# ScalarE makes one of the six source one-hots of each turn of an edge-counting loop

## The chip, the cores and the metric

The kernel runs on 1 core of one Trainium2 chip. The metric is the device time of one launch in microseconds (us). Before the change it is 1877.79 us, the median of three runs that lie between 1873.97 and 1879.28 us.

## The reference, cut to what matters

The program is one layer of a graph network on 1250 nodes of 512 features: a graph attention over the edges, beside it a linear attention over all nodes, then a mixture of 32 experts. The change touches only how the edges are brought into the attention. In the reference that is done by gathers and segment sums over 41250 edges, sorted by their target `dst`:

```python
alpha = jnp.einsum('ehc,ehc->eh', q[dst], k[src]) / np.sqrt(OUT_DIM)
amax = jax.ops.segment_max(alpha, dst, num_segments=n)
ex = jnp.exp(alpha - amax[dst])
denom = jax.ops.segment_sum(ex, dst, num_segments=n)
msg = (ex / denom[dst])[:, :, None] * v[src]
agg = jax.ops.segment_sum(msg, dst, num_segments=n)
```

The kernel computes dense scores for all pairs of nodes instead, and weights each pair by how many edges run between the two. For that it needs the 1250 x 1250 matrix of edge counts.

## The kernel before, in words

The kernel is one program of stages, each of them a block in which every engine has an instruction stream of its own, and a barrier between two blocks: normalisation, the linear attention, the counting stage `stage_count` (L473 to L590), the folding of weights `stage_fold`, the attention, a tail, and the experts.

**Counting.** The source nodes are split in two halves ("sides") of 625 columns; a row of the count matrix is a pair (target node, side), so there are 2500 rows. They are made in 20 windows of 128 rows. An edge goes to TensorE as two one-hot rows: one says which of the window's 128 rows the edge belongs to (`c_dst_hot`), one says which of the 625 source columns (`c_src_hot`), and a matmul over 125 edges adds the product of the two to the window's counts in PSUM (`c_acc`). Edges come in blocks of 375, which are 3 steps of 125 edges (`SUB = 3`). Two blocks make a turn (`SETS = 2`): buffer set ("ring") 0 holds the first one and ring 1 the second one, and nothing else is doubled. So a turn has two target one-hots (one instruction each, 125 x 384) and six source one-hots (125 x 625 each).

**What sets the order.** Which blocks a window needs is data: earlier stages leave a first and a stop block for each window in `span_row`. Every engine that takes part runs `windows` (L499): it reads the two numbers of the window into registers (`span`, L494), does the window's first turn outside of a loop, reads the two numbers of the next window, and then runs the other turns in a `Fori` loop (L510), whose body is one turn. The loop exists once for each of the 20 windows, as they are unrolled.

- VectorE (`hot`, L544): waits on the semaphore `hot_used` until the ring's buffers are free (its target is the register `serial`), makes the target one-hot (L547) and three source one-hots (L549). Each of the three raises `hot_ready`.
- TensorE (`add`, L575): for each step waits for `hot_ready`, does two matmuls (313 and 312 columns, L579), and raises `hot_used`. At the end of a window two matmuls with zeros close the sums (L587) and raise `counted`. A window's sums go to one of two PSUM buffers, and `start` (L571) waits until ScalarE has copied the sums of the window two before (`copied`).
- ScalarE (L556): for each window waits for `counted`, and from the third window on for the store of the window two before (`stored`), and copies the sums in two instructions to `count_out` (L562), two buffers of uint16.
- SyncE (L516): first issues the loads of the weights of the stage after this one, and three large stores of zeros (L519 to L522); then, window by window, the store of the counts (L527).

## Time and profile before

| what | value |
|---|---|
| time of the runs | 1877.79 us (1873.97 to 1879.28) |
| time of the profiled execution | 1882.22 us |
| its span, first to last instruction | 1880.5 us |
| TensorE busy | 1638.9 us (87%) |
| VectorE busy | 1032.5 us (55%) |
| ScalarE busy | 485.4 us (26%) |
| mean granted TensorE clock | 0.944 of full speed |

A busy share is one of the whole span; the counting stage is only the stretch from about 208 to 411 us, and its limits are its own. The rows of the trace give start and duration of instructions, counted from the span's start; an engine name with a q at its end is that engine's sequencer, which handles registers, branches and waits and is not counted as busy.

### The profile page before, as it was taken

To read this page: it belongs to the slowest core of one execution; us is meant where nothing else is said; L and a number is where in the kernel's file an instruction comes from. 1 tells how busy PE (TensorE), PEld (TensorE's weight loads), DVE (VectorE), ACT (ScalarE), POOL (GpSimd) and SP (SyncE) were. 2 spreads that over 40 slices of the span, in tenths; PEclk is the share of its full clock that TensorE was granted. 3 is DMA by queue.
4 is the path that set the end of the run, shared out by engine and by line. 5 is a ranking of instruction groups with operands and counts; after the bars stand their busy time and mean duration, and the time that the engine had idled before them with its cause. 6 is when DMAs were issued, how large, how long until landed. Compare 5 with 4: busy or idle time off the path is not lost. (4 is left out here: it accounts for less than half of the span.)

```text
span 1880.5 us, 25703 instructions
## 1 busy us (share of the span) xinstructions
PE 1638.9 (87%) x8978; PEld 1348.0 (72%) x8978; DVE 1032.5 (55%) x2323; ACT 485.4 (26%) x876; POOL 187.0 (10%) x178
## 2 busy tenths in 40 slices
PE   4889668879999799999999999999998871899993
PEld 3777333338887589897899889897887761777772
DVE  7336769985553255445545545445566664555551
ACT  3122100013332122112212212112233321455551
POOL 0700000000000044400000000000001112111121
PEclk8989889989999899999999999999999985899997
DMA  5001540004442243312011111111112217799985
GB/s 151 1 0 34 202 167 21 15 18 168 167 167 90 65 126 98 89 52 80 24 46 53 51 57 42 42 46 35 64 34 68 67 38 264 253 335 327 325 252 126
DMA packets 100689, 200.29 MB, mean 107 GB/s; under 512 B 8617, under 2 KB 11433, under 8 KB 100565
## 3 DMA queue, kind: packets, MB, share of 16 engines
q1 hardware_dynamic: 75758, 150.53, 23.5%
q0 software_dynamic: 11472, 22.35, 5.4%
q10 hardware_dynamic: 13399, 26.64, 4.1%
q8 instruction: 34, 0.56, 0.1%
q14 instruction: 26, 0.21, 0.0%
HBM read 148.94 MB, written 55.65 MB: 109 GB/s over the span
## 5 line engine op out<-in xcount | busy, mean ns | idle before, releaser
L579 PE MATMUL c_acc<-c_src_hot,c_dst_hot 125*128 125x313 bf16 x852 | 146.1, 312 | 54.6 <-DVE c_src_hot L549 38.7
L579 PEld LDWEIGHTS c_acc<-c_src_hot,c_dst_hot 125*128 125x128 bf16 x852 | 65.6, 107 | 135.2 <-DVE c_src_hot L549 105.1
L549 DVE TENSOR_SCALAR c_src_hot<-g_side_no,g_col 125x625 bf16<-125x625 f16 x426 | 137.0, 379 | 0.0
L1565 ACT ACTIVATE a_score<-a_score,a_shift 125x1254 f32<-125x1254 f32 x40 | 53.8, 1345 | 303.7 <-DVE a_shift L1656 303.7
L2397 DVE TENSOR_TENSOR e_down_lo<-e_weights,e_down_hi 128x512 fp32r<-128x512 f32 x128 | 79.9, 687 | 88.9 <-ACT e_down_hi L2344 88.8
L2456 PEld LDWEIGHTS e_mid_bank<-e_rows_t,e_weights 128*128 128x128 f32 x1024 | 121.3, 195 | 8.7 <-ACT e_rows_t L2327 5.3
L2456 PE MATMUL e_mid_bank<-e_rows_t,e_weights 128*128 128x98 f32 x1024 | 120.9, 277 | 5.0 <-ACT e_rows_t L2327 5.0
L1760 PE MATMUL a_bank_c<-xnT_hi,a_query_w_hi 128*128 (+1 forms) x320 | 94.5, 295 | 9.9 <-DVE a_query_w_lo L1622 9.9
L1760 PE MATMUL a_bank_c<-xnT_lo,a_query_w_hi 128*128 (+1 forms) x320 | 92.5, 289 | 0.0
L1760 PE MATMUL a_bank_c<-xnT_hi,a_query_w_lo 128*128 (+1 forms) x320 | 92.2, 288 | 0.0
L1801 PE MATMUL a_bank_b<-a_value_hi,a_prob_t_hi 125*125 125x512 f32 x200 | 81.3, 406 | 0.0
L1801 PE MATMUL a_bank_a<-a_value_hi,a_prob_t_hi 125*125 125x512 f32 x200 | 81.1, 406 | 0.0
L1801 PE MATMUL a_bank_b<-a_value_lo,a_prob_t_hi 125*125 125x512 f32 x200 | 80.6, 403 | 0.0
L1801 PE MATMUL a_bank_b<-a_value_hi,a_prob_t_lo 125*125 125x512 f32 x200 | 80.1, 401 | 0.0
L1801 PE MATMUL a_bank_a<-a_value_lo,a_prob_t_hi 125*125 125x512 f32 x200 | 79.6, 398 | 0.0
L1801 PE MATMUL a_bank_a<-a_value_hi,a_prob_t_lo 125*125 125x512 f32 x200 | 79.5, 398 | 0.0
L547 DVE TENSOR_TENSOR c_dst_hot<-g_dst_no,g_code 125x384 bf16<-125x384 f16 x142 | 59.6, 420 | 26.1 <-PE c_acc L579 20.1
L1661 DVE SCALAR_TENSOR_TENSOR a_score<-a_count,a_score 125x1254 f32<-125x1254 uint16 x40 | 59.7, 1492 | 22.2 <-ACT a_score L1565 22.2
L1760 PEld LDWEIGHTS a_bank_c<-xnT_hi,a_query_w_hi 128*128 128x128 f32 x320 | 64.2, 201 | 10.3 <-DVE a_query_w_lo L1622 10.3
L2344 ACT ACTIVATE e_down_hi<-e_weights 128x512 fp32r<-128x512 f32 x128 | 69.6, 617 | 0.0
L1678 DVE SCALAR_TENSOR_TENSOR a_hold<-a_bank_b,a_inv_den,a_hold 125x512 f32<-125x512 f32 x18 | 13.5, 751 | 99.4 <-PE a_bank_b L1801 99.4
L839 DVE TENSOR_TENSOR f_turn_lo<-f_turn_bank,f_turn_hi 128x512 fp32r<-128x512 f32 x64 | 42.7, 689 | 43.2 <-ACT f_turn_hi L756 39.9
(399 smaller groups left out, 3864.7 us busy)
## 6 DMA issues: line engine op xcount, KB each, us to landing
e_weights<-in_L_ffn_W SPq DMA_DIRECT2D x64, 1024.0 KB, 9.8
a_count<-counts_dram SPq DMA_DIRECT2D x40, 305.2 KB
a_hold<-hidden_dram ACTq DMA_DIRECT2D x18, 500.0 KB
hidden_dram<-a_hold ACTq DMA_DIRECT2D x15, 500.0 KB
slots_in_dram<-c_zero_rows SPq DMA_DIRECT2D x1, 6296.5 KB
e_rows<-slots_in_dram SPq DMA_DIRECT2D x32, 196.8 KB
f_query_raw<-in_L_gnn_Wq SPq DMA_DIRECT2D x4, 1024.0 KB
f_key_raw<-in_L_gnn_Wk SPq DMA_DIRECT2D x4, 1024.0 KB, 8.0
```

The costliest lines, as they stand in the source:

```text
L547: dve.tensor_tensor(dst_hot[:, ring, :, :], edges.dst_no[:, w, :, :], codes, ALU.is_equal)
L549: dve.tensor_scalar(src_hot[:, ring, k, :], edges.side_no[:, :], edges.col[:, bass.ds(r * SUB + k, 1)], None, ALU.is_equal).then_inc(hot_r ...
L579: ins = pe.matmul(acc[w % 2][:, i, 0:cols.stop - cols.start], dst_hot[:, ring, :, k], src_hot[:, ring, k, cols], start=opens and k == 0, s ...
L839: dve.tensor_tensor(part[1][:, j, :], turn_bank[u % 2][:, :], part[0][:, j, :].bitcast(F32), ALU.subtract).then_inc(turn_ready, 1)
L1565: act.activation(score[t][:, :], score[t][:, :], ACT.Exp, bias=shift[:, t:t + 1], scale=SCALE).then_inc(exp_done, 1)
L1661: dve.scalar_tensor_tensor(score[t][:, :], count[t][:, :], 1.0, score[t][:, :], ALU.mult, ALU.mult, accum_out=den[:, t:t + 1]).then_inc(we ...
L1678: dve.scalar_tensor_tensor(held[:, t, :], bank[0:TOK, 0, :], inv_den[:, t:t + 1], held[:, t, :], ALU.mult, ALU.add).then_inc(added, 1)
L1760: ins = pe.matmul(half(bank_c, m), query_w[x][:, c, P * m:P * (m + 1)], xnT[y][:, c, bass.ds(g * GRP, GRP)], start=(c == 0 and n == 0), st ...
L1801: ins = pe.matmul(pair[t][0:TOK, 0, :], prob_t[x][:, s, TOK * t:TOK * (t + 1)], value[y][:, s, :], start=(s == 0 and n == 0), stop=(s == N ...
L2344: act.activation(down_t[k % 2][0][:, c, :], down[k][:, c, :], ACT.Copy).then_inc(down_hi, 1)
L2397: ins = dve.tensor_tensor(down_t[k % 2][1][:, c, :], down[k][:, c, :], down_t[k % 2][0][:, c, :].bitcast(F32), ALU.subtract)
L2456: ins = pe.matmul(mid_bank[k % 2][:, CAP * h:CAP * (h + 1)], up[k][:, c, P * h:P * (h + 1)], rows_t[k % 2][:, c, :], start=(c == 0), stop= ...
```

## The change

ScalarE now runs `windows` as well. In each turn it makes the last of the six source one-hots (ring 1, step 3) in two instructions: the distance of each column number from the edge's source column, by `Abs` with the column as bias, into a new buffer `c_apart`, and then the positive part of one minus that distance, by `Relu`, which is 1 where the distance is 0 and 0 elsewhere. VectorE leaves that one out. The one-hot has one buffer, as before. ScalarE waits for its own `Abs` before the `Relu`, for `hot_used` (all steps of the turn before) before it overwrites the one-hot, and for its own `Relu` before it goes on. TensorE waits for this step on a semaphore of its own, `act_hot_ready`. The copies of a window's sums move: those of window w-1 now come behind the first turn of window w, through a new argument `between`; the last window's copies come at the end.

```diff
@@ stage_count
+        apart = b.sb("c_apart", [TOK, SIDE], F16)
+        apart_ready = b.sem("c_apart_ready")
+        act_hot_ready = b.sem("c_act_hot_ready")
...
-        def windows(engine, start, block, end):
+        def windows(engine, start, block, end, between=lambda w: None):
...
                 if w + 1 < NW:
                     first, stop = span(engine, w + 1)
+                between(w)
                 with engine.Fori(now, until, SETS) as r:
...
-                for k in range(SUB):
+                for k in range(SUB - 1 if ring == SETS - 1 else SUB):
                     dve.tensor_scalar(src_hot[:, ring, k, :], edges.side_no[:, :], edges.col[:, bass.ds(r * SUB + k, 1)], None,
                                       ALU.is_equal).then_inc(hot_ready, 1)
...
         @block.scalar
         def _(act):
-            for w in range(NW):
+            used = act.alloc_register("c_act_used")
+            act.reg_mov(used, SETS * SUB)
+            turn = act.alloc_register("c_act_turn")
+            act.reg_mov(turn, 1)
+
+            def hot(w, r, ring, opens):
+                if ring < SETS - 1:
+                    return
+                act.activation(apart[:, :], edges.side_no[:, :], ACT.Abs, bias=edges.col[:, bass.ds(r * SUB + (SUB - 1), 1)],
+                               scale=-1.0).then_inc(apart_ready, 1)
+                act.wait_ge(apart_ready, turn)
+                act.wait_ge(hot_used, used)
+                act.activation(src_hot[:, ring, SUB - 1, :], apart[:, :], ACT.Relu, bias=1.0, scale=-1.0).then_inc(act_hot_ready, 1)
+                act.wait_ge(act_hot_ready, turn)
+                act.reg_add(used, used, SETS * SUB)
+                act.reg_add(turn, turn, 1)
+
+            def take(w):
+                if w < 0:
+                    return
                 act.wait_ge(counted, w + 1)
                 if w >= 2:
                     act.wait_ge(stored[w % 2], 16 * (w // 2))
...
+            windows(act, lambda w: None, hot, lambda w: None, lambda w: take(w - 1))
+            take(NW - 1)
...
                 for k in range(SUB):
-                    pe.wait_ge(hot_ready, serial)
+                    by_act = ring == SETS - 1 and k == SUB - 1
+                    if by_act:
+                        pe.wait_ge(act_hot_ready, turn)
+                    else:
+                        pe.wait_ge(hot_ready, serial)
```

## Rows read from the trace of the kernel before

**Rows 1.** Groups of instructions of the counting stage, 209.5 to 409 us

```profile
L549 DVE TENSOR_SCALAR c_src_hot<-g_side_no,g_col 125x625 bf16<-125x625 f16 x426 | 137.0, 379 | 0.0
```

**Rows 2.** Timeline of VectorE, 340 to 365 us: start, duration, what

```profile
354.99 0.42 DVE L547 TENSOR_TENSOR c_dst_hot<-g_dst_no,g_code 125x384 bf16<-125x384 f16 x1
...
356.58 0.43 DVE L547 TENSOR_TENSOR c_dst_hot<-g_dst_no,g_code 125x384 bf16<-125x384 f16 x1 [0.30 <-PE c_acc L579]
356.93 0.97 DVE L549 TENSOR_SCALAR c_src_hot<-g_side_no,g_col 125x625 bf16<-125x625 f16 x3
357.81 0.42 DVE L547 TENSOR_TENSOR c_dst_hot<-g_dst_no,g_code 125x384 bf16<-125x384 f16 x1
```

**Rows 3.** Timeline of ScalarE: copies of the sums of the last windows

```profile
272.90 0.76 ACT L562 ACTIVATE c_count_out<-c_acc 128x313 uint16<-128x313 f32 x2 [10.01 <-PE c_acc L587]
280.62 0.76 ACT L562 ACTIVATE c_count_out<-c_acc 128x313 uint16<-128x313 f32 x2 [6.96 <-PE c_acc L587]
290.76 0.76 ACT L562 ACTIVATE c_count_out<-c_acc 128x313 uint16<-128x313 f32 x2 [9.38 <-PE c_acc L587]
...
403.24 0.76 ACT L562 ACTIVATE c_count_out<-c_acc 128x313 uint16<-128x313 f32 x2 [9.73 <-PE c_acc L587]
408.10 0.76 ACT L562 ACTIVATE c_count_out<-c_acc 128x313 uint16<-128x313 f32 x2 [4.10 <-PE c_acc L587]
```

**Rows 4.** Groups of ScalarE over the span: busy, mean ns | idle before

```profile
L2344 ACT ACTIVATE e_down_hi<-e_weights 128x512 fp32r<-128x512 f32 x128 | 69.6, 617 | 0.0
L1565 ACT ACTIVATE a_score<-a_score,a_shift 125x1254 f32<-125x1254 f32 x40 | 53.8, 1345 | 303.7 <-DVE a_shift L1656 303.7
...
L1157 ACT ACT_TABLE_LOAD x10 | 12.8, 1283 | 5.0 <-PEq L1383 4.4 <-issue 0.5
...
L2123 ACT ACTIVATE m_query<-m_query,m_scale 125x512 f32<-125x512 f32 x10 | 7.2, 723 | 7.1 <-DVE m_query L2140 7.1
```

**Rows 5.** Timeline of VectorE: two dependent instructions

```profile
205.24 0.17 DVE L117 TENSOR_TENSOR m_out_scratch<-m_out_scratch,m_out_root_in 125x10 f32<-125x10 f32 x1
205.44 0.17 DVE L118 TENSOR_SCALAR m_out_scratch<-m_out_scratch 125x10 f32<-125x10 f32 x1
```

**Rows 6.** Line L2375, ScalarE's sequencer in a loop: ns min/median/max, starts

```profile
L2375 ACTq FUSED_REGOPS  x6: 50/50/50, 1640.1 to 1793.2; - x6
L2375 ACTq ALU_OP  x6: 35/35/35, 1670.5 to 1823.7; - x6
L2375 ACTq COMPARE_BRANCH  x6: 40/45/50, 1670.5 to 1823.7; - x6
```

**Rows 7.** Lines L495 and L510, sequencers at a window's start, 343 to 348 us

```profile
L495 DVEq TENSOR_LOAD <-g_span_row x1: 315/315/315, 344.9 to 344.9; - x1
L495 PEldq TENSOR_LOAD <-g_span_row x1: 336/336/336, 346.3 to 346.3; - x1
...
L510 DVEq MOVE  x2: 36/36/36, 346.3 to 347.8; - x2
...
L510 PEldq FUSED_REGOPS  x1: 78/78/78, 347.6 to 347.6; - x1
```

**Rows 8.** Timeline of all engines about the stall, 248 to 275 us

```profile
250.77 0.43 PE L587 MATMUL c_acc<-c_zeros 125*128 125x313 bf16 x2
261.49 1.41 ACT L562 ACTIVATE c_count_out<-c_acc 128x313 uint16<-128x313 f32 x4 [31.15 <-DMA counts_dram<-c_count_out]
262.30 5.19 PEld L579 LDWEIGHTS c_acc<-c_src_hot,c_dst_hot 125*128 125x128 bf16 x24 [11.43 <-ACT c_count_out L562]
272.84 0.67 PEld L579 LDWEIGHTS c_acc<-c_src_hot,c_dst_hot 125*128 125x128 bf16 x6 [0.30 <-issue]
```

**Rows 9.** Timeline of TensorE's weight loads at the stage's start

```profile
210.85 2.45 PEld L579 LDWEIGHTS c_acc<-c_src_hot,c_dst_hot 125*128 125x128 bf16 x10 [0.15 <-DVE c_src_hot L549]
```

**Rows 10.** Busy time in stretches; the granted clock stands behind POOL

```profile
253.00:266.70 13.70, 4.39 (x17) 2.54 (x18) 2.23 (x7) 1.41 (x4) 0.00 (x0) 0.50 0.42 134
...
280.00:400.00 120.00, 96.63 (x591) 43.58 (x588) 115.37 (x377) 9.85 (x26) 0.00 (x0) 1.00 0.05 18
```

More of the change, by code:

```diff
@@ L568, in _ @@
             pe.reg_mov(serial, 1)
+            turn = pe.alloc_register("c_pe_turn")
+            pe.reg_mov(turn, 1)
             pe.wait_ge(consts, 1)
@@ L581, in add @@
                     ins.then_inc(hot_used, 1)
-                    pe.reg_add(serial, serial, 1)
+                    if by_act:
+                        pe.reg_add(turn, turn, 1)
+                    else:
+                        pe.reg_add(serial, serial, 1)
             def end(w):
```

## The prediction, made before the change was run

> **What bounds the kernel now.** I read the groups of instructions of the counting stage first, for the durations; then the timeline of VectorE, for the distance between its instructions, which is shorter than their durations; then the copies on ScalarE, which mark the windows' ends; then the sequencers' lines; last the stretch of the stall. From 280 to 400 us VectorE is busy for 115.4 of 120 us and ScalarE for 9.9 [rows 10], so in this stage VectorE paces and ScalarE has room, on average. The distances tell what an instruction is worth: three source one-hots take 0.97 us at 0.38 each, so one costs 0.29 of VectorE's time; block to block is 1.22 us [rows 1, 2], a turn 2.43 us. At a window's start VectorE loses a little: 1.59 us to the next block in place of 1.22, for its sequencer reads the next window's numbers then, in another window from 344.9 to 346.3 [rows 2, 7]. There are 426 source one-hots, so 71 turns [rows 1]. The last 15 windows end at 272.90 to 408.10 us [rows 3]: nine last 10.1 to 10.5 us (4 turns), five 7.7 to 8.0 (3 turns), one 4.9 (2 turns); that is 53 turns in 135.2 us, 38 of them inside loops. Before them is a stall: the third window's copies wait until 261.49 us for the first window's store, and TensorE, which had closed the fourth window by 251.2 and was up against two full PSUM buffers, resumes at 262.3 [rows 8].
>
> **VectorE's part, removed.** One one-hot of 0.29 us in each turn: a loop turn falls from 2.43 to 2.14. In a window's first turn it is worth about 0.13, since there the sequencer's reading, 1.4 us on TensorE [rows 7], is what is late, and leaving out one instruction only spares its issue (the 35 to 50 ns of a step, two or three times over) [rows 6]. If VectorE stayed the pace, the last 15 windows would gain 38 x 0.29 + 15 x 0.13 = 13.0 us.
>
> **ScalarE's loop turn, added.** All of it is one dependent chain, as each step waits for the one before.
> - Abs, 625 columns with a column as bias. Nearest rows: 512 columns with a per-partition operand 723 ns, 1254 with one 1345, so 0.84 ns per column [rows 4], and 0.82 us. Without that operand (617 for 512) it is 0.71, the lower bound. The Trainium skill ("ScalarE: Activation LUTs", What ACT_TABLE_LOAD costs) gives (N+335)/1.2 ns for a pointer bias, an estimate of 0.80 us here; by it the sum would be some 2 us less.
> - Relu: its bias is the constant 1.0; 0.71 to 0.82 by the same rows, I take 0.82, as for Abs.
> - Abs to Relu: a dependent pair on VectorE shows 0.03 us between end and start [rows 5], and a second wait is one more instruction of the sequencer, whose steps are 0.04 to 0.05 long [rows 6]. I take 0.15, bounds 0.05 and 0.20.
> - Relu to the next Abs: the wait, two register additions, the loop's addition, the branch and the address of the bias follow on each other, none ahead. Their durations are 35 to 50 ns each [rows 6], five or six of them up to 0.25 us, and as much again between them: 0.45, bounds 0.25 and 0.60.
> In sum 2.24 us, bounds 1.7 and 2.44. It was to hide behind 2.14; it does not, by a little. Below 2.14 VectorE is the pace, so a loop turn costs 2.14 to 2.44.
>
> **ScalarE's first turn of a window, added and moved.** Here the chain grows: Abs 0.82, 0.15, Relu 0.82, then 0.20 for the wait and the additions; then the two numbers of the next window, 1.4 us from TensorE's first load at 346.3 to 347.7 [rows 7]; then the copies of the window before, 0.76 us [rows 3], with 0.15 for their two waits. The next Abs is queued behind all of it. Sum 4.30 us, bounds 3.75 (the short ends of the terms) and 4.60. While it lasts TensorE has no sixth one-hot and VectorE, whose ring-1 buffers are not freed, stops too: the one-hot has a single buffer, so nothing can be made ahead in the calm turns. The last window reads no numbers (-1.4).
>
> **The last 15 windows.** 15 x 4.30 + 38 x 2.24 - 1.4 = 148.2 us against 135.2: +13.0 us. With the low bounds 15 x 3.75 + 38 x 2.14 - 1.4 = 136.2, +1.0; with the high ones 160.3, +25.1.
>
> **The stall, made longer.** The third window's copies stood behind nothing but themselves. Now they stand in ScalarE's stream ahead of the loop of the fourth window. Until 261.49 the wait holds, for it hangs on the store queue, which nothing here moves. So the fourth window, which was closed at 251.2 in its shadow, has its three loop turns left when the wait ends. After it: copies 0.76, Abs, gap and Relu 1.79, to 264.0. TensorE then runs at the lower of its two levels (0.50 until 266.7 before, 4.4 us after it resumed) [rows 8, 10], where a step takes (2.45 - 0.13) / 4 = 0.58 us against (0.67 - 0.13) / 2 = 0.27 at full clock [rows 8, 9]: sixth step to 264.6, next turn 6 x 0.58 to 268.1, the last at 2.24 to 270.3. The fifth window takes 4.30 + 3 x 2.24 = 11.0, to 281.3, against 272.9: +8.4 us, bounds 6.5 and 10. ScalarE reaches the wait some 15 us before 261.49 even when slowed, so the first three windows cost nothing.
>
> **TensorE** loses nothing by its own new waits: at full clock six steps are 1.6 us of 2.24. The barrier's end follows the last copies, as now. No DMA is added; that of each window's counts is issued one turn later, beside some 5% of DMA load. I price that at nothing: the stores of later windows are needed two windows on. If that cover went, as in the stall, it would be one wait.
>
> **Sum.** 13.0 + 8.4 = +21.4 us. The profiled execution took 1882.2 us for a span of 1880.5, so 1903.6; it lies 4.4 us above the median of the runs, from which the forecast is 1899. Everything behind the stage moves as a whole.
>
> **The rule against the change.** A one-hot costs VectorE 0.29 us and ScalarE 1.64 in two passes [rows 2, 4]. The Trainium skill ("ScalarE: Activation LUTs", Rules for kernel authors) says to do relu and plain arithmetic on VectorE, up to about 3x faster per element in 16 bits. The rows agree with it, though by itself it would only matter once ScalarE is late.
>
> **Rivals.**
> A, the forecast, 0.60: ScalarE paces, the clock holds outside of the stall. Own range 1885 to 1913 (+7.5 and +35).
> B, the clock falls as well, 0.20. A first turn of 4.3 us gives TensorE 1.6 us of work. From 280 to 400 us, with TensorE busy 96.6 of 120 us, the full level held; after it had stopped in the stall, the low one was granted [rows 10]. The new windows, 4 x 1.6 us of work in 11.0, lie between, and no row says on which side. A turn at that level takes TensorE 6 x 0.58 = 3.5 us, 1.2 over ScalarE's 2.24. One such turn in each of 15 windows: +18, 1917; two in each, 1935. For it: the idle stretches come every 9 to 11 us. Against: much of a slow turn hides while ScalarE makes its next pair.
> C, faster: VectorE stays the pace, 0.08. Its place is the first turn: it decides if everything that ScalarE does between one Relu and the next, numbers and copies included, fits into VectorE's first turn, 2 x 1.22 + 0.37 - 0.13 = 2.7 us. Then -13.0, and the stall's tail at +7: -6, 1872. For it speaks ScalarE's idle share, against it the 1.4 us of reading and the 0.76 of copies on top of 1.8.
> D, the reading of the numbers is hidden, 0.09: ScalarE's sequencer runs ahead while Abs and Relu are still being worked on. Then a first turn is 2.9, the 15 windows 15 x 2.9 + 38 x 2.24 = 128.6, -6.6, with +7 from the stall 0: 1878. Against it: the wait for its own Relu stands ahead of the reading, and VectorE's reading began only at 344.9, not earlier in its work [rows 7]. The Trainium skill ("Advanced Engine Details and Errata", Sequencer Loop) says that "Other engine instructions can be read & queued while ucode executes", which is what D would need.
> E, a function table is loaded at each use and the change does not do what it says, 0.03: a load takes 1.28 us [rows 4], two in each of 71 turns +182 us. The Trainium skill ("ScalarE: Activation LUTs", Table sets) has relu and abs in every set, by which E falls away; no Abs is in this trace.
>
> **How the numbers follow.** About 0.3% (5.6 us) is what a measurement of this kernel can tell from no change. C gives most of faster; D and the edge of C are within; A, B and E are slower. Likeliest 1899. The range 1879 to 1930 holds A, D's upper part and B but for two low turns in every window.
>
> **What would show it.** 71 Abs and 71 Relu of 0.8 us; loop turns of 2.2 to 2.3 us; windows of 11.0 and 8.8 us instead of 10.1 and 7.7; TensorE's idle put down to ScalarE's one-hot, most of it at window starts; VectorE busy less, waiting for TensorE; the third window's copies still near 261.5, with three turns of the fourth window behind them. Wrong: windows under 10 us (C or D), clock at 0.50 after 285 us (B), table loads in the stage (E), or a release of the wait at another time.

## The result, and the profile after

The changed kernel takes 1872.97 us, the median of 20 runs (1865.14 to 1878.19); the kernel before, beside it, 1880.16 us, the median of 20, of which one took 2155.86 us and the others 1870.61 to 1887.84. The ratio is 0.9961, with a 95% interval of 0.9945 to 0.9976: the change makes the kernel faster by 0.4%, some 7 us. The forecast was 1899 us and slower, its range began at 1879: it missed in size and in sign.

The profiled execution of the changed kernel has a span of 1868.9 us against 1880.5, at nearly the same clock over the whole (0.946 and 0.944). From here on three marks cut the span: the stage runs from VectorE's first target one-hot to the start of the last copy, and inside it the fifth window's end (the first matmul on `c_zeros` of that window) divides the part with the stall from the 15 windows behind it.

| | before | after | difference |
|---|---|---|---|
| stage begins at | 209.8 us | 205.0 us | -4.8 |
| from there to the fifth window's end | 62.7 | 68.0 | +5.3 |
| last 15 windows, end to end | 135.2 | 125.1 | -10.1 |
| stage in all | 198.6 | 193.9 | -4.7 |
| from the stage's end to the end of the span | 1472.1 | 1470.0 | -2.1 |

The first line isn't the change's: in the profiles of this study the stage begins anywhere between 203.6 and 213.6 us, and nothing ahead of it was altered. The last line is small beside what single profiles show there: the 14 of this study lie between 1467.1 and 1474.0 us. But they fall into two groups. The four kernels in which VectorE makes all six one-hots lie at 1472.1 to 1474.0, the ten others at 1467.1 to 1470.4. No run shows why, so it stays open whether 2 to 4 us behind the stage belong to the change. (The launch is shorter by 7 us, the stage by 4.7.) What the change does in the stage is in the two middle rows, and the forecast for these was +8.4 and +13.0. The marks that end the part with the stall, before and after:

```profile
272.44 0.43 PE L587 MATMUL c_acc<-c_zeros 125*128 125x313 bf16 x2
```

```profile
273.06 0.43 PE L622 MATMUL c_acc<-c_zeros 125*128 125x313 bf16 x2
```

The groups of instructions of the counting stage, 205 to 412 us (after the bar: busy time, mean ns of one; then the idle time ahead of them with what ended it, where `issue` means that the engine waited for nothing that the profile shows):

```profile
L611 PE MATMUL c_acc<-c_src_hot,c_dst_hot 125*128 125x313 bf16 x426 | 128.9, 318 | 53.1 <-DVE c_src_hot L553 33.5 <-ACT c_src_hot L573 18.1
...
L553 DVE TENSOR_SCALAR c_src_hot<-g_side_no,g_col 125x625 bf16<-125x625 f16 x355 | 117.0, 384 | 0.0
...
L551 DVE TENSOR_TENSOR c_dst_hot<-g_dst_no,g_code 125x384 bf16<-125x384 f16 x142 | 60.0, 422 | 42.0 <-PE c_acc L611 34.0 <-issue 8.0
L569 ACT ACTIVATE c_apart<-g_side_no,g_col 125x625 f16<-125x625 f16 x71 | 58.3, 821 | 25.0 <-ACT c_src_hot L573 18.8 <-issue 6.2
L573 ACT ACTIVATE c_src_hot<-c_apart 125x625 bf16<-125x625 f16 x71 | 51.4, 724 | 5.6 <-PE c_acc L611 3.4
L585 ACT ACTIVATE c_count_out<-c_acc 128x313 uint16<-128x313 f32 x20 | 8.7, 435 | 46.2 <-DMA counts_dram<-c_count_out 22.4 <-issue 22.2 <-PE c_acc L622 1.4
```

VectorE makes 355 source one-hots instead of 426 [rows 1], and ScalarE has 71 Abs of 821 ns and 71 Relu of only 724. TensorE's 18.1 us of waiting for ScalarE are one wait, in the stall. In the calm windows behind it there is none. That is seen in the waits between 280 and 400 us (engine, line, what it waited for; us in total, times, the longest), of which these are all:

```profile
PEld c_acc L611 <- DVE c_src_hot L553: 59.3, 184, 1.4
PE c_acc L611 <- DVE c_src_hot L553: 16.4, 37, 1.1
ACT c_count_out L585 <- issue: 16.2, 13, 1.2
ACT c_apart L569 <- ACT c_src_hot L573: 13.3, 36, 0.4
DVE c_dst_hot L551 <- PE c_acc L611: 9.9, 13, 1.1
ACT c_count_out L585 <- PE c_acc L622: 1.4, 1, 1.4
ACT c_src_hot L573 <- PE c_acc L611: 0.3, 1, 0.3
ACT c_count_out L585 <- ACT c_src_hot L573: 0.2, 1, 0.2
```

No line has TensorE waiting for `ACT c_src_hot`. VectorE waits for TensorE 13 times, once a window. The stretches (busy time of each engine with the count of its instructions; behind POOL the granted clock, the DMA share and GB/s) show VectorE at 107.7 of 120 us and ScalarE at 86.8, which were 115.4 and 9.9 [rows 10]; the clock holds its full level of 2.4 GHz, and in the stall stands at the lower one, 1.2, as before:

```profile
237.60:261.50 23.90, 5.79 (x23) 3.01 (x23) 3.93 (x13) 4.54 (x7) 0.00 (x0) 0.50 0.62 213
...
280.00:400.00 120.00, 101.27 (x634) 50.40 (x632) 107.66 (x350) 86.75 (x130) 0.00 (x0) 1.00 0.06 20
```

The timeline of ScalarE (start, duration, what, idle time before it), first the stall, then one whole window of four turns, 279.80 to 289.11:

```profile
232.95 0.72 ACT L573 ACTIVATE c_src_hot<-c_apart 125x625 bf16<-125x625 f16 x1
256.07 0.76 ACT L585 ACTIVATE c_count_out<-c_acc 128x313 uint16<-128x313 f32 x2 [22.39 <-DMA counts_dram<-c_count_out]
...
279.80 0.82 ACT L569 ACTIVATE c_apart<-g_side_no,g_col 125x625 f16<-125x625 f16 x1 [0.31 <-ACT c_src_hot L573]
280.65 0.72 ACT L573 ACTIVATE c_src_hot<-c_apart 125x625 bf16<-125x625 f16 x1
282.62 0.76 ACT L585 ACTIVATE c_count_out<-c_acc 128x313 uint16<-128x313 f32 x2 [1.25 <-issue]
283.26 0.82 ACT L569 ACTIVATE c_apart<-g_side_no,g_col 125x625 f16<-125x625 f16 x1
284.12 0.72 ACT L573 ACTIVATE c_src_hot<-c_apart 125x625 bf16<-125x625 f16 x1
285.25 0.82 ACT L569 ACTIVATE c_apart<-g_side_no,g_col 125x625 f16<-125x625 f16 x1 [0.41 <-ACT c_src_hot L573]
286.10 0.72 ACT L573 ACTIVATE c_src_hot<-c_apart 125x625 bf16<-125x625 f16 x1
287.23 0.82 ACT L569 ACTIVATE c_apart<-g_side_no,g_col 125x625 f16<-125x625 f16 x1 [0.41 <-ACT c_src_hot L573]
288.08 0.72 ACT L573 ACTIVATE c_src_hot<-c_apart 125x625 bf16<-125x625 f16 x1
289.11 0.82 ACT L569 ACTIVATE c_apart<-g_side_no,g_col 125x625 f16<-125x625 f16 x1 [0.31 <-ACT c_src_hot L573]
```

Read the distances between the Abs. The first turn is 283.26 - 279.80 = 3.46 us: Abs 0.82, a gap of 0.03, Relu 0.72, then 1.25 in which the sequencer reads the next window's numbers and passes the two waits of the copies, and 0.64 from the copies' start to the next Abs. The loop turns are 1.99, 1.98 and, out of the loop into the next window, 1.88 us. So ScalarE needs 3.46 + 1.99 + 1.98 + 1.88 = 9.31 us for a window of four turns. The stall is also here: the third window's copies wait 22.4 us for the first window's store, as they did before [rows 8], but now ScalarE's one-hots of the fourth window stand behind them. From the moment of the release to the fifth window's end it takes 272.44 - 261.49 = 10.95 us before and 273.06 - 256.07 = 16.99 after. This stretch is called the tail of the stall from here on.

VectorE at the same place, one window later:

```profile
289.29 0.98 DVE L553 TENSOR_SCALAR c_src_hot<-g_side_no,g_col 125x625 bf16<-125x625 f16 x3
290.16 0.43 DVE L551 TENSOR_TENSOR c_dst_hot<-g_dst_no,g_code 125x384 bf16<-125x384 f16 x1
290.50 0.69 DVE L553 TENSOR_SCALAR c_src_hot<-g_side_no,g_col 125x625 bf16<-125x625 f16 x2
291.92 0.43 DVE L551 TENSOR_TENSOR c_dst_hot<-g_dst_no,g_code 125x384 bf16<-125x384 f16 x1 [0.74 <-PE c_acc L611]
```

A block of three one-hots takes 1.21 us, one of two 0.92, so a turn 2.13. The block of two at the window's start takes 291.92 - 290.16 = 1.76: a pause of 0.84 us, where before it was 1.59 against 1.22, that is 0.37 [rows 2]. The view puts the idle time down to a matmul, but the sequencer's rows show that another thing comes last:

```profile
L498 DVEq TENSOR_LOAD <-g_span_row x2: 300/306/311, 281.0 to 290.3; - x2
```

and, from the line of the loop (L514), the step that follows the reading:

```profile
L514 DVEq FUSED_REGOPS  x2: 98/98/98, 282.2 to 291.6; - x2
```

(ns min/median/max, first and last start.) VectorE's reading begins at 290.3 (this is the first of the two numbers) and has ended by 291.6. Only then can the sequencer come to the next block's wait. VectorE's windows of four turns are 4 x 2.13 + 0.84 = 9.36 us, and that is what the trace shows from end to end. The two engines are level: 9.36 and 9.31 us.

### The profile page after: what moved, and what is told of

It is laid out like the page before. It is cut to its first block and busy times, and to the rows that moved or that the text cites. A ratio compares the mean times of both kernels' runs of the same rounds, so it can differ in the third digit from the quotient of the medians.

```text
span 1868.9 us, 26110 instructions
## 1 busy us (share of the span) xinstructions
PE 1629.5 (87%) x8978; PEld 1347.6 (72%) x8978; DVE 1010.5 (54%) x2252; ACT 592.7 (32%) x1018; POOL 186.5 (10%) x178
## 5 line engine op out<-in xcount | busy, mean ns | idle before, releaser
L611 PEld LDWEIGHTS c_acc<-c_src_hot,c_dst_hot 125*128 125x128 bf16 x852 | 71.0, 108 | 125.0 <-DVE c_src_hot L553 90.8
L553 DVE TENSOR_SCALAR c_src_hot<-g_side_no,g_col 125x625 bf16<-125x625 f16 x355 | 117.0, 384 | 0.0
L569 ACT ACTIVATE c_apart<-g_side_no,g_col 125x625 f16<-125x625 f16 x71 | 58.3, 821 | 25.0 <-ACT c_src_hot L573 18.8
```

The lines of the kernel that those rows point to most:

```text
L553: dve.tensor_scalar(src_hot[:, ring, k, :], edges.side_no[:, :], edges.col[:, bass.ds(r * SUB + k, 1)], None, ALU.is_equal).then_inc(hot_r ...
L569: act.activation(apart[:, :], edges.side_no[:, :], ACT.Abs, bias=edges.col[:, bass.ds(r * SUB + (SUB - 1), 1)], scale=-1.0).then_inc(apart ...
L611: ins = pe.matmul(acc[w % 2][:, i, 0:cols.stop - cols.start], dst_hot[:, ring, :, k], src_hot[:, ring, k, cols], start=opens and k == 0, s ...
```

## The experiments

The theory after the comparison has three parts. (1) In the calm windows ScalarE's side (9.31 us) and the side of VectorE and TensorE (9.36) are level, so neither would gain anything alone. (2) What the change loses it loses in the stall, because the copies were moved into ScalarE's stream ahead of a loop that TensorE needs. (3) VectorE's pause at a window's start is what keeps the gain at 10 us instead of the 13 of the forecast. The rivals: ScalarE paces alone (the forecast's mechanism with smaller numbers); the stall is as long without the moved copies; the pause is TensorE's doing. The measurements of all kernels together, each from its own profile (us) and against the kernel before timed on the same chip:

| kernel | ratio, 95% interval | stage | to the fifth window's end | last 15 windows |
|---|---|---|---|---|
| before | | 198.6 | 62.7 | 135.2 |
| after | 0.9961 [0.9945, 0.9976] | 193.9 | 68.0 | 125.1 |
| light_act | 0.9965 [0.9946, 0.9983] | 190.1 | 64.1 | 125.2 |
| light_dve | 0.9964 [0.9944, 0.9985] | 190.1 | 64.9 | 124.5 |
| heavy_act | 1.0022 [1.0001, 1.0043] | 205.3 | 71.5 | 133.0 |
| step_mid | 0.9974 [0.9960, 0.9989] | 195.7 | 70.1 | 124.9 |
| before_six | 0.9952 [0.9934, 0.9970] | 189.4 | 53.4 | 135.2 |
| after_six | 0.9889 [0.9852, 0.9926] | 175.0 | 49.0 | 125.2 |
| before_early | 0.9967 [0.9946, 0.9988] | 190.8 | 60.9 | 129.1 |
| after_early | 0.9917 [0.9884, 0.9949] | 186.2 | 67.7 | 117.7 |
| before_both | 0.9904 [0.9869, 0.9939] | 179.6 | 49.6 | 129.1 |
| both | 0.9794 [0.9761, 0.9827] | 167.5 | 48.7 | 118.0 |
| five_steps | 0.9920 [0.9887, 0.9954] | 189.1 | 60.7 | 127.6 |
| take_first | 1.0103 [1.0069, 1.0138] | 217.0 | 71.3 | 144.9 |

In the kernels that keep the stall, the column to the fifth window's end also moves with the moment at which the first window's store lands. Counted from the stage's start that is 51.7 us before and 51.0 after, but 47.6 in light_act, 48.1 in light_dve and 54.4 in heavy_act. The tail behind it varies less (16.99 us after, 16.5, 16.8 and 17.2 in these three, 18.2 in step_mid), and the last 15 windows don't depend on it.

### ScalarE made lighter: light_act

Abs and Relu work on 313 of the 625 columns; the others of that one-hot stay zero, so those edges aren't counted.

```diff
-act.activation(apart[:, :], edges.side_no[:, :], ACT.Abs, ...
+act.activation(apart[:, 0:313], edges.side_no[:, 0:313], ACT.Abs, ...
-act.activation(src_hot[:, ring, SUB - 1, :], apart[:, :], ACT.Relu, ...
+act.activation(src_hot[:, ring, SUB - 1, 0:313], apart[:, 0:313], ACT.Relu, ...
```

> Abs and Relu work on 313 of 625 columns, so ScalarE's chain is about 0.5 us shorter in each turn; the other columns of the one-hot stay zero, so the counts are not complete. Theory 1 (VectorE and ScalarE run at nearly the same pace, VectorE 9.36 and 7.23 us for a window of 4 and 3 turns, ScalarE 9.31 and 7.34): windows stay at 9.1 to 9.4 and 7.1 to 7.3 us, ScalarE now waits for TensorE's steps, and the stage gains under 2 us. Theory 2 (ScalarE alone paces): windows fall to about 8.5 us or to whatever VectorE can do with its first turn hidden, and the stage gains 5 us or more.

The two instructions take 561 and 464 ns. The last 15 windows take 125.2 us against 125.1, and ScalarE waits where it did not (two of the waits between 280 and 400 us):

```profile
PEld c_acc L616 <- DVE c_src_hot L557: 59.1, 183, 1.4
ACT c_src_hot L578 <- PE c_acc L616: 27.1, 36, 1.1
```

So half a microsecond less per turn on ScalarE brings nothing in the calm windows: VectorE and TensorE alone need 125.2. The stage as a whole is 3.8 us shorter than in the changed kernel, more than the 2 that were expected, but 3.4 of that is the earlier landing of the store (47.6 for 51.0), which is not the edit's.

### VectorE made lighter: light_dve

One of VectorE's five source one-hots of a turn is made on 312 of 625 columns (the others stay zero, those edges aren't counted).

```diff
+n = SIDE if k or ring else 312
-dve.tensor_scalar(src_hot[:, ring, k, :], edges.side_no[:, :], edges.col[...
+dve.tensor_scalar(src_hot[:, ring, k, 0:n], edges.side_no[:, 0:n], edges.col[...
```

> VectorE makes one of its five source one-hots on 312 of 625 columns, some 0.13 us less in each turn; the rest stays zero, so the counts are not complete. Theory 1: windows of 3 turns stay at 7.3 us and those of 4 fall by at most 0.1, because ScalarE's chain of 7.34 and 9.31 us is right behind. Theory 2: no change at all. Theory 3 (VectorE alone paces): windows fall by 0.13 a turn, to 8.85 and 6.85, and the stage gains 8 us.

VectorE's block of three is shorter by 0.08 us (1.13 for 1.21), not by 0.13. If VectorE alone paced, 53 turns would gain 4 us; they gain 0.6. The last 15 windows take 124.5 us. That is what ScalarE's own stream adds up to: 15 x 3.46 + 23 x 1.98 + 15 x 1.88 - 1.1 for the last window, which reads nothing, = 124.5. Now TensorE's waits for ScalarE appear (two of the waits between 280 and 400 us), and it is they that show that ScalarE holds this kernel:

```profile
PEld c_acc L616 <- ACT c_src_hot L578: 7.0, 23, 0.5
PE c_acc L616 <- ACT c_src_hot L578: 0.5, 3, 0.2
```

Each side alone gives what both give together, within 0.7 us: part (1) stands, and "ScalarE paces alone" falls.

### ScalarE made heavier: heavy_act

A copy of 128 columns into an unused tile, once a turn, ahead of Abs.

```diff
+spare = b.sb("c_spare", [TOK, SIDE], F16)
...
+act.activation(spare[:, 0:128], edges.side_no[:, 0:128], ACT.Copy)
 act.activation(apart[:, :], edges.side_no[:, :], ACT.Abs, ...
```

> One small copy of 128 columns more on ScalarE in each turn, ahead of the Abs, some 0.2 us of its chain. Theories 1 and 2: all of it is paid, windows of 4 turns go from 9.3 to about 10.1 us, and the stage is 71 x 0.2 = 14 us longer, so about +0.75% against the changed kernel and +0.4% against the kernel before. Theory 3: no change.

The copy takes 310 ns but lengthens a turn less than the 0.2 us that were expected: the loop turn is 2.12 us (+0.14) and the first turn 3.64 (+0.18), for Abs starts 0.20 to 0.22 us behind the copy's start, and the gap behind Relu is shorter (0.34 for 0.41). The last 15 windows grow by 7.9 us to 133.0 (53 turns at 0.14 to 0.18 are 7.4 to 9.5), the windows to 9.88 and 7.76 us. The stage grows by 11.4 us instead of 14; 3.3 of them are the later landing of the store. There is no slack left on ScalarE: from here on what is added to a turn is paid. By that, an estimate: had ScalarE's turns been as long as forecast, 0.26 us more in each loop turn and 0.84 in each first turn, the last 15 windows would have been some 22 us longer and the change slower.

### The sixth step made the fifth: step_mid

TensorE takes ScalarE's one-hot as the second of the ring's three steps, not as the last.

```diff
-for k in range(SUB):
+for k in ((0, SUB - 1, 1) if ring == SETS - 1 else range(SUB)):
```

> TensorE takes ScalarE's step second in ring 1 instead of last, so that VectorE's last one-hot is TensorE's last step. If VectorE's stall of 0.84 us at a window's start (0.38 before the change) comes from its sequencer being released one TensorE step later, the stall falls by 0.2 to 0.3 us and windows of 4 turns last 9.1 us as far as VectorE goes; under theory 1 ScalarE's 9.31 then holds them at 9.3. If the stall has another cause, it stays 0.84.

It missed. The pause of VectorE at a window's start is 0.79 us instead of 0.82 to 0.84, not shorter by 0.2 or more, and the last 15 windows take 124.9 us. So the order of the steps isn't the lever.

### No stall, with and without the change: before_six and after_six

Six buffers for the counts instead of two, in either kernel, so that no copy waits for a store in the stall. The store semaphores and SyncE's stores are changed in the same way, which the cut leaves out.

```diff
-count_out = [b.sb(f"c_count_out{i}", [P, SIDE], U16) for i in range(2)]
+count_out = [b.sb(f"c_count_out{i}", [P, SIDE], U16) for i in range(6)]
-    if w >= 2:
-        act.wait_ge(stored[w % 2], 16 * (w // 2))
+    if w >= 6:
+        act.wait_ge(stored[w % 6], 16 * (w // 6))
...
```

> The kernel before with six buffers for a window's copied sums in place of two (and six store semaphores), so that no copy waits for the first window's store. The wait that held TensorE for 11 us before the fifth window should be gone: the fifth window ends about 11 us after the fourth instead of 21.7, and the stage is some 11 us shorter, ratio about 0.994. If the counting were held by the memory traffic itself and not by the wait, the gain would be under 3 us.

> The changed kernel with the same six buffers. Theory: the change moved the waiting copies ahead of the fourth window's loop, and this costs 6 to 8 us of what it gains elsewhere. Then the fourth window, 31.25 us in the changed kernel, lasts 9.5 to 11, the stage is 20 us shorter than in the changed kernel, and the ratio to the kernel before is about 0.985, that is 8 to 12 us better than the kernel before with six buffers. Rival: the moved copies cost nothing, and the changed kernel gains the same 11 us from six buffers as the kernel before, ratio 0.990.

The third and fourth windows' copies with six buffers and with the change. None of them waits for a DMA any more:

```profile
236.49 0.76 ACT L585 ACTIVATE c_count_out<-c_acc 128x313 uint16<-128x313 f32 x2 [2.34 <-issue]
248.63 0.76 ACT L585 ACTIVATE c_count_out<-c_acc 128x313 uint16<-128x313 f32 x2 [2.45 <-issue]
```

Taking the stall away is worth 9.3 us to the fifth window's end in the kernel before (62.7 to 53.4; 11 were expected) and 19.0 in the changed one (68.0 to 49.0; 20 were expected). The difference, 9.7 us, is what the stall costs the change: without it the change gains 4.4 us up to the fifth window's end in place of losing 5.3. Two things are in it. The tail is 6.0 us longer. And the first windows' gain, some 4 us, is covered by a wait that ends when the store lands, wherever the copies stand. The last 15 windows are untouched in both (135.2, and 125.2 for 125.1).

That the longer tail comes from the moved copies is shown by two runs further down: where the copies stand as before (five_steps, in which TensorE also has a step less to do) it is 10.1 us, and where they stand ahead of the fourth window's first turn as well (take_first) it is 21.4. Part (2) stands for the 6 us of the tail, and with it the forecast's mechanism there. The change on top of six buffers is worth 14.4 us of the stage, instead of 4.7. The fourth window, expected at 9.5 to 11 us in after_six, takes 12.2, and the ratio, 0.9889, is short of the 0.985 that was expected.

### The reading taken apart: before_early and after_early

The next window's two numbers are read one behind the first block, the other behind the second, on VectorE and TensorE; ScalarE in the changed kernel reads one ahead of the wait for Abs and one ahead of the wait for Relu. The edit, shortened:

```diff
-if w + 1 < NW:
-    first, stop = span(engine, w + 1)
+got = []
+reads = [lambda: got.append(engine.value_load(...)), lambda: got.append(engine.value_load(...))] if w + 1 < NW else []
+# in a block, behind its instructions (ScalarE: ahead of each of its two waits)
+if reads:
+    reads.pop(0)()
```

> The kernel before with the reading of the next window's two numbers split: the first behind ring 0 of a window's first turn, the second behind ring 1, on VectorE and TensorE. If VectorE's 0.38 us at each window's start is its sequencer's 1.4 us of reading in one piece, it goes away: windows of 4 turns last 9.75 us and of 3 turns 7.3, the stage gains 6 to 7 us, ratio about 0.9965. If TensorE's own reading holds the windows, or something else, they stay 10.1 and 7.7.

> The changed kernel with the reading split in the same way, and on ScalarE done while Abs and Relu are still being worked on, so that it is hidden. Theory 1 says that both chains have to get shorter for the window to get shorter; here both do: VectorE's stall of 0.84 falls to 0 to 0.3, ScalarE's 1.25 between Relu and copies to about 0.3. Windows of 4 turns last 8.5 to 8.8 us, those of 3 turns 6.4 to 6.7, and the stage gains about 12 us on the changed kernel, ratio about 0.990. Had only one of the two mattered, the run would show it as waits of that engine.

The last 15 windows fall from 135.2 to 129.1 us in the kernel before and from 125.1 to 117.7 in the changed one, the windows of four and of three turns to 9.71 and 7.28, and to 8.78 and 6.65, all as expected. The stage of the changed kernel gains 7.7 us, not the 12 that were expected: 7.4 in these windows and next to nothing ahead of them, where the stall stands. ScalarE at a window's start in the second:

```profile
292.24 0.82 ACT L575 ACTIVATE c_apart<-g_side_no,g_col 125x625 f16<-125x625 f16 x1 [0.30 <-ACT c_src_hot L581]
293.35 0.72 ACT L581 ACTIVATE c_src_hot<-c_apart 125x625 bf16<-125x625 f16 x1 [0.28 <-PE c_acc L621]
294.25 0.76 ACT L595 ACTIVATE c_count_out<-c_acc 128x313 uint16<-128x313 f32 x2 [0.18 <-ACT c_src_hot L581]
294.89 0.82 ACT L575 ACTIVATE c_apart<-g_side_no,g_col 125x625 f16<-125x625 f16 x1
```

The copies now follow Relu by 0.18 us, where 1.25 lay between: the reading lies under Abs and Relu. Its first turn is 2.65 us, and in that Relu waits for TensorE. In the change as made the reading stood behind the wait for ScalarE's own Relu and couldn't begin earlier. The Trainium skill ("Advanced Engine Details and Errata", Sequencer Loop) says that the sequencer pushes an engine's instruction into a queue and that the waiting is done there, and the trace agrees: the reading no longer adds to the time between Relu and the copies. VectorE's pause shrinks to 1.15 - 0.92 = 0.23 us in most windows. The pause was a sequencer's reading in one piece: part (3) stands as to the reading. The edit splits TensorE's reading too, so these two runs don't tell by themselves whose reading it was; the rows of VectorE's sequencer above, and five_steps below, say that VectorE's own comes last and that TensorE's stands right behind it.

### The two edits together: both and before_both

> The changed kernel with six buffers for the counts and with the next window's numbers read behind the first and the second block (on ScalarE during Abs and during Relu). Theory: the two effects lie in different places, the stall and the window starts, and add. The stage took 193.9 us in the changed kernel, 175.0 with six buffers and 186.2 with the early reading, so 175.0 - 7.7 = 167 or less (three more windows now run at their own pace): 163 to 168 us, windows of 8.8 and 6.7 us, ratio to the kernel before 0.982 to 0.986. Rival: with the stall gone the clock or the reading of code holds the early windows, and they stay near 12 us each; then the stage takes 171 us or more.

> The kernel before with the same two edits, VectorE making all six one-hots. It tells what ScalarE's share is worth once neither the stall nor the reading hides it. Theory: the stage takes 189.4 - 7.8 = 181 to 182 us, windows of 9.7 and 7.3 us, ratio 0.990 to 0.993; so the change is then worth 14 to 18 us, about 0.2 to 0.29 us for each of the 71 turns. Rival (the gain of the change came from the window starts alone): the difference to the changed kernel with both edits is under 8 us.

The changed kernel with both edits is the fastest of the study: 1841.55 us, a ratio of 0.9794 [0.9761, 0.9827], a little better than expected, with a stage of 167.5 us as expected. The last 15 windows take 118.0 us and the part ahead of them 48.7. The rival falls, though a trace of it is there: the second to the fifth window take 8.8, 9.4, 10.8 and 11.8 us, the last two still more than in the calm. The DMA engines are still busy for 0.89 or more of that time; what holds these windows wasn't tested. The kernel before with both edits gains 0.96%, its stage takes 179.6 us (181 to 182 were expected). The difference of the stages is 12.1 us, of which 11.1 in the last 15 windows. That is under the 14 to 18 that were expected and far over the 8 of the rival. So free of stall and of most of the reading the change is worth 12 us in the stage, 0.17 us a turn, not the 0.29 that the one-hot costs VectorE. The launches differ by more, 19.2 us (1860.73 and 1841.55). Of the 16.9 between the two profiled spans 4.8 lie behind the stage, where no run shows the cause.

### VectorE and TensorE alone: five_steps

The kernel before without the sixth step on VectorE and on TensorE, and with ScalarE only copying. Those edges aren't counted; the tile that closes a window is of ones, so every count is higher by 125. The loop over the steps is cut in the same way on VectorE and on TensorE; the tile's edit is left out here.

```diff
-dve.sem_inc(hot_used, 2 * SUB)
+dve.sem_inc(hot_used, 2 * SUB - 1)
-for k in range(SUB):
+for k in range(SUB - 1 if ring == SETS - 1 else SUB):
-dve.reg_add(serial, serial, SUB)
+dve.reg_add(serial, serial, SUB - 1 if ring == SETS - 2 else SUB)
```

> The kernel before without the sixth step: VectorE doesn't make that one-hot, TensorE doesn't multiply by it, ScalarE does nothing but its copies, and the tile added at a window's end is of ones (so the counts are other numbers). VectorE's work is what it is in the changed kernel. If VectorE's pause at a window's start grew from 0.38 to 0.84 us because TensorE, waiting for ScalarE's one-hot and then with three steps in a row, frees the ring's buffers later, the pause falls back to 0.4 to 0.6 us and the last 4-turn windows take 4 x 2.13 + 0.5 = 9.0 to 9.15 us. If it grew because VectorE itself has one instruction less to work on while its sequencer reads, it stays at 0.8 and the windows at 9.3 to 9.4. The stall stays short, since the third window's copies are nobody's obstacle: fifth window's end 11 us or less after the release. Ratio 0.990 to 0.994.

The first number came out and the second didn't. VectorE around a window's start:

```profile
344.68 0.42 DVE L547 TENSOR_TENSOR c_dst_hot<-g_dst_no,g_code 125x384 bf16<-125x384 f16 x1
...
346.21 0.43 DVE L547 TENSOR_TENSOR c_dst_hot<-g_dst_no,g_code 125x384 bf16<-125x384 f16 x1 [0.52 <-PE c_acc L579]
...
347.43 0.42 DVE L547 TENSOR_TENSOR c_dst_hot<-g_dst_no,g_code 125x384 bf16<-125x384 f16 x1
347.57 1.21 PEld L579 LDWEIGHTS c_acc<-c_src_hot,c_dst_hot 125*128 125x128 bf16 x10 [1.69 <-DVE c_src_hot L549]
...
348.71 0.43 DVE L547 TENSOR_TENSOR c_dst_hot<-g_dst_no,g_code 125x384 bf16<-125x384 f16 x1 [0.27 <-PE c_acc L579]
```

The pause at the reading is 346.21 - 344.68 - 0.92 = 0.61 us. Of its growth from 0.37 to 0.84 us, then, 0.24 stays when TensorE has no sixth step and is VectorE's own (one instruction less to work on while its sequencer reads). The other 0.23 comes with TensorE's sixth step; its place in the order is worth 0.05 at most (step_mid). But the windows take 9.5 us, more than the 9.36 of the changed kernel, for a second pause stands two blocks later: 348.71 - 347.43 = 1.28 against 0.92, so 0.36 us. TensorE reads the same numbers itself in that time; its weight load resumes at 347.57 after 1.69 us of idle time, and VectorE waits for the buffer that this frees late. In the changed kernel no second pause is seen behind the longer first one. So with VectorE's pause shorter TensorE's reading came up behind it; that this is also why the one-hot's 0.29 us don't come back in a first turn is an inference, which no run isolates. The tail of the stall is short, as expected: 10.1 us from the release to the fifth window's end at 266.08.

```profile
255.99 1.41 ACT L562 ACTIVATE c_count_out<-c_acc 128x313 uint16<-128x313 f32 x4 [31.93 <-DMA counts_dram<-c_count_out]
```

### The copies ahead of the first turn: take_first

ScalarE takes a window's sums at the start of the next window, not behind its first turn.

```diff
-windows(act, lambda w: None, hot, lambda w: None, lambda w: take(w - 1))
+windows(act, lambda w: take(w - 1), hot, lambda w: None)
```

> The changed kernel with the copies of the window before ahead of a window's first turn on ScalarE, not behind it. Theory: ScalarE then waits for TensorE's close of the window (about 0.9 us after its own last Relu) before it copies, and begins the first Abs after both; 15 windows at 0.8 to 1.2 us more (10.1 to 10.5 and 8.0 to 8.4), and the whole fourth window, not three turns of it, waits behind the stalled copies (+2 to 3 us). Stage 207 to 215 us, ratio 1.003 to 1.008. Rival: TensorE's lag behind ScalarE is slack that carries over, and the windows grow by under 0.4 us, ratio under 1.000.

Slower by 1% (1.0103), more than expected (up to 1.008, with a stage of at most 215 us; it takes 217.0), and the rival falls. ScalarE's timeline, first the release of the stall, then a window's start:

```profile
260.67 0.76 ACT L585 ACTIVATE c_count_out<-c_acc 128x313 uint16<-128x313 f32 x2 [20.50 <-DMA counts_dram<-c_count_out]
...
327.43 0.72 ACT L573 ACTIVATE c_src_hot<-c_apart 125x625 bf16<-125x625 f16 x1
330.14 0.76 ACT L585 ACTIVATE c_count_out<-c_acc 128x313 uint16<-128x313 f32 x2 [1.99 <-PE c_acc L622]
...
331.63 0.72 ACT L573 ACTIVATE c_src_hot<-c_apart 125x625 bf16<-125x625 f16 x1
333.77 0.82 ACT L569 ACTIVATE c_apart<-g_side_no,g_col 125x625 f16<-125x625 f16 x1 [1.42 <-issue]
```

ScalarE waits 1.99 us for TensorE to close the window, then copies, then has a first turn with 1.42 of reading. The two add where the change as made lets the reading cover TensorE's lag: 10.4 and 8.2 us a window, at times 11.5, and 144.9 us for the last 15. The tail of the stall is 282.09 - 260.67 = 21.4 us, 4.4 more than in the changed kernel (2 to 3 were expected), for now the whole fourth window stands behind the copies. Where the copies stand is worth 20 us in the last 15 windows; of these two places the change has the better one. A later place, or another engine for the copies, wasn't tried.

## Why the prediction was wrong

The step that failed is how the forecast priced a window: it took ScalarE's turns too long, and it added ScalarE's first turn to loop turns of at least 2.14 us, as if nothing could be made up between them. In place of "ScalarE paces, at 11.0 us a window" the runs show two engines that are level, at 9.31 and 9.36 us. Point by point:

**ScalarE's loop turn, 2.24 forecast, 1.98 measured (1.88 into the next window).** Abs came as forecast (0.82). The other three terms were too long: Relu 0.72 where 0.82 was taken, Abs to Relu 0.03 where 0.15 was taken, Relu to Abs 0.41 or 0.31 for 0.45. For Relu the row without an operand, 0.71, was the nearest and was kept as a bound only; for the gap the only row of a dependent pair said 0.03 [rows 5]. With a constant bias the instruction costs 724 ns, about the 0.71 us that the forecast had worked out for an instruction without an operand. By the Trainium skill ("ScalarE: Activation LUTs", What ACT_TABLE_LOAD costs) a per-partition operand adds about 93 ns; the trace agrees, 821 against 724. Over the last 15 windows ScalarE's loop turns add up to 23 x 1.98 + 15 x 1.88 = 73.7 us, 11.4 less than 38 x 2.24.

**ScalarE's first turn, 4.30 forecast, 3.46 measured.** The reading's 1.4 us came from TensorE; between Relu and the copies lie 1.25 us on ScalarE for what the forecast put at 1.75 (0.20, 1.4 and 0.15). The copies block for 0.64, not 0.76, and Relu and the gap give the rest. The low bound, 3.75, lay above the truth. Worth 15 x 0.84 = 12.6 us. By these two steps ScalarE's own stream is 124.5 us instead of 148.2.

**"Nothing can be made ahead in the calm turns".** This step failed as well, and with it the point from which rival C decides. Its worth can be told apart: with every term of ScalarE as measured, the forecast's own working (a first turn of ScalarE, then loop turns no shorter than VectorE's) gives 15 x 3.46 + 38 x 2.13 - 1.1 = 131.7 us. The too long terms are 16.5 us of the miss (148.2 to 131.7), and the way of adding them is the other 6.6 (131.7 to 125.1). It asked whether ScalarE's first turn fits into VectorE's (2.7 us). It doesn't, at 3.46 against 2.13 + 0.84 = 2.97, and still costs nothing: ScalarE's loop turns are 0.15 us shorter than VectorE's 2.13, Abs has a tile of its own and needs no free buffer, and Relu is ready before TensorE comes to its step. What has to fit is the whole window, 9.31 into 9.36. light_act and light_dve show that both sides come out there.

**VectorE's gain, 13.0 forecast; 10.0 measured with ScalarE out of the way (light_act).** The loop turns gained their 0.29 to 0.30 each. The first turns were to gain 0.13 and lost 0.1 or so, as the pause grew from 0.37 to 0.84. The prediction had seen that the reading is late there, but not that the pause would grow by more than the 0.29 which leave VectorE's work; five_steps puts 0.24 of the growth down to VectorE's shorter block and 0.23 to TensorE's sixth step.

**The stall, +8.4 forecast.** The mechanism was right and the release came where it was said (51.0 us into the stage, before 51.7). The tail took 10.95 us before and 16.99 after: +6.0, just under the lower bound of 6.5; up to the fifth window's end the change loses 5.3. five_steps and take_first show the cause. The fifth window's turns were priced with ScalarE's too long terms (11.0 us, and it took 9.36): 1.6 us of the 2.4 by which the term was too large.

**TensorE, the barrier, the DMAs, priced at nothing**: nothing is seen of them in the waits of the calm windows. B isn't seen (clock 1.00 from 280 to 400 us), nor E (no table load in the stage; the Trainium skill, "ScalarE: Activation LUTs", Table sets, has both functions in every set, and the trace agrees). D came true only after the edit of after_early. The outcome lies at C's time of 1872, but by luck and not by C's working: the windows gained 10.1 us for its 13.0, the stall lost 5.3 for its 7, and the launch gained 2.5 us more than the stage.

**Chances.** A, B and E, the cases in which the change is slower, had 0.83 together. That rested on terms taken from the upper half of their bounds, several times in one dependent chain, and multiplied by 53 turns. Nor could the range reach the truth: its low end for the windows, +1.0 us, has a first turn of 3.75 and a loop turn held at 2.14, so it needed both the shorter first turn and the other way of adding.

## What to carry to other kernels

When work moves to an engine with room on average, add up its whole period (first turn, loop turns, reading, copies) and compare it with the other engine's whole period; here a first turn that was 0.5 us too long cost nothing, as the three later turns, 0.15 to 0.25 us shorter each, repaid it and TensorE wasn't yet waiting for that one-hot. An engine that takes on a new stream must not wait in that stream for something slow: here one wait on a store, moved ahead of a loop, cost 6 us and hid 4 more, and four more buffers gave both back. Look at a gain's cover before its size: the instruction that was taken away, 0.29 us, had covered a part of a register reading, and the change is worth more with the stall gone and the reading split (12 us of the stage) than alone (4.7).

## What the runs showed of the hardware

- A register load by a sequencer (TENSOR_LOAD) takes 0.27 to 0.32 us on ScalarE and VectorE in the calm windows of the changed kernel. With the DMA engines 98% busy, between 213 and 236 us, the three first loads of a reading have medians of 0.83 and 0.89 us, and the longest takes 1.34:

```profile
L498 DVEq TENSOR_LOAD <-g_span_row x3: 316/891/1010, 214.2 to 233.1; - x3
...
L498 ACTq TENSOR_LOAD <-g_span_row x3: 287/831/1336, 214.6 to 233.8; - x3
```

  In the same part of after_six, with the DMA engines 93% busy from 230 to 250 us, a window's reading costs ScalarE 2.3 to 2.5 us instead of 1.25 (the `issue` ahead of the copies at 236.49 and 248.63 us above). That the traffic is the cause is likely but not tested.
- A 128-column copy of 310 ns put between two other instructions of ScalarE lengthened the loop turn by 0.14 us only (heavy_act).
